# A tuned convolution megakernel: other slots for the pieces of a step, and pair results kept in SBUF for a last stage in eight groups

### What does this kernel compute?

```python
# block 0: convolution whose 3x3 weights depend on the image
pooled = x.mean(axis=(2, 3))
h = relu(pooled @ fc1_w.T)
kern = (h @ fc2_w.T + fc2_b).reshape(B, C, CH)
cw = einsum('bct,otij->bocij', kern, cog_weight)
dyn_w = sigmoid(cw) * weight[None]
x = x + vmap(conv3x3)(_gn(x), dyn_w)          # _gn: group norm of the input, 32 groups

# block 1: deformable convolution with batch norm
om = conv3x3(xn, w_off) + b_off               # xn = _gn(x), 27 channels
dy, dx, m = om[:, :9], om[:, 9:18], sigmoid(om[:, 18:])
sampled = bilinear(xn, py = row + ky + dy, px = column + kx + dx) * m
y = einsum('nckhw,ock->nohw', sampled, w) + b
y = (y - mean) * rsqrt(var + 1e-5) * gamma + beta   # over images and pixels
x = x + relu(y)
```

### What was edited?

Several pieces get another slot. On TensorE the fifth spread goes from slot 6 to 7, the second projection from 3 to 2, the offset taps end in slot 3 instead of 4, the convolution taps are 2, 2 and 5 in slots 5 to 7 instead of 3, 3, 3, and the second small product of a step goes from slot 2 to 4. On ScalarE the row distance comes behind the first column distance (slot 1), the high part of the offsets and others shift by one or two slots, and on VectorE dyn_split goes from slot 3 to 2 and the group norm scales from 6 to 4. The results of all pairs are written to one buffer in SBUF (`y_all`, in `last_mem`), so that their stores, their loads and the waits for both go; the last stage works in eight groups of two pairs instead of four of four. The lines of the branch that isn't taken are left out here.

```diff
--- before.py
+++ after.py
@@ -44,6 +44,8 @@
 HC = TAPS * C // 2
 HALVES = ((0, 5), (5, TAPS))
 YCH = 4
+FQ = 2
+FG = PAIRS // FQ
 YRP = (H // 2) // YCH
 WSCALE1, WSCALE2 = 16.0, 64.0
 EPS = 1e-5
@@ -87,11 +89,22 @@
 
 
 
-SPREAD_AT = {1: 0, 2: 1, 3: 2, 5: 3, 6: 4}
-OFF_TAPS = ((), (0, 3), (1, 4), (6, 2), (5, 7, 8), (), (), ())
+SPREAD_AT = {1: 0, 2: 1, 3: 2, 5: 3, 7: 4}
+DIST_AT = {1: 0, 2: 1, 3: 2, 5: 3, 7: 4}
+ROW_DIST_AT, ROW_TENT_AT, OFFSETS_AT, OFFSET_HIGH_AT, TURN_AT = 1, 1, 4, 7, 6
+Z_OUT_AT = (1, 3)
+RESIDUAL_AT = (0, 0, 0, 0, 0, 0, 0)
+NORM1_AT, A_HIGH_AT = 3, (3, 7)
+NORM2_AT, B_HIGH_AT = 0, (2, 5)
+SIGMOID_AT = (3, 4)
+GATE_AT, SPLIT_AT = 1, 2
+SMALL_AT = (1, 4)
+KERNELS_AT = 3
+SCALE_AT = 4
+OFF_TAPS = ((), (0, 3, 1), (4, 6), (2, 5, 7, 8), (), (), (), ())
 EARLY_CONV_TAPS = ((0,), (3,), (1,), (4, 6), (2,), (5,), (7,), (8,))
-CONV_TAPS = ((), (), (), (), (), (0, 3, 1), (4, 6, 2), (5, 7, 8))
-Z_AT = (0, 3)
+CONV_TAPS = ((), (), (), (), (), (0, 3), (1, 4), (6, 2, 5, 7, 8))
+Z_AT = (0, 2)
 STATS1 = ((0, 5), (0, 6), (0, 7), (1, 1), (1, 3), (1, 5), (1, 6))
 NORM1 = {3: (3, 0), 6: (3, 1), 0: (2, 2), 1: (2, 3)}
 NORM2 = {2: (1, 0), 4: (1, 1), 5: (1, 2), 6: (1, 3)}
@@ -129,6 +142,7 @@
         xn2_d = nc.dram_tensor("x2", (PAIRS, 128, HW), F32, kind="Internal").ap()
         om_d = nc.dram_tensor("offsets", (PAIRS * BANDS, 128, GPX), F32, kind="Internal").ap()
         y_d = nc.dram_tensor("y_own", (PAIRS, PX2, YCH * PX2), F32, kind="Internal").ap()
+
 
         ident = sb("ident", [128, 128])
         grp = sb("grp", [128, 128])
@@ -194,7 +208,7 @@
         yp = sb("yp", [PXP, 2, H // 2, 2, OWN])
         last_mem = sb("last_mem", [128, PAIRS * YCH * PX2])
         g_oh = sb("g_oh", [128, BPX], F16)
-        ysb = sb("ysb", [PX2, 2, YCH * PX2])
+        ysb = sb("ysb", [PX2, YCH * PX2])
         sty = sb("sty", [PX2, PAIRS, 6])
 
         mvy = sb("mvy", [PX2, 2])
@@ -217,8 +231,6 @@
         x_ld = [sem(f"x_ld{i}") for i in range(3)]
         awin_ld = [sem(f"awin_ld{i}") for i in range(2)]
         bwin_ld = [sem(f"bwin_ld{i}") for i in range(2)]
-        y_out = [sem(f"y_out{i}") for i in range(2)]
-        fy_ld = [sem(f"fy_ld{i}") for i in range(4)]
         f_st = sem("f_st")
         block = ctx.enter_context(nc.Block())
 
@@ -254,8 +266,8 @@
             b = g % BANDS
             return range(z_need(b - 1) if b else 0, z_need(b))
 
-        y_all = last_mem[0:PX2, :].rearrange("p (g q n) -> p g q n", g=4, q=4)
-        x1_all = xa[0:PX2, :, :].rearrange("p a n -> p (a n)")[:, 0:PAIRS * YCH * PX2].rearrange("p (g q n) -> p g q n", g=4, q=4)
+        y_all = last_mem[0:PX2, :].rearrange("p (q n) -> p q n", q=PAIRS)
+        x1_all = xa[0:PX2, :, :].rearrange("p a n -> p (a n)")[:, 0:PAIRS * YCH * PX2].rearrange("p (q n) -> p q n", q=PAIRS)
 
 
         g_x2 = xa[:, 0, :]
@@ -275,8 +287,8 @@
             turned_y = Zp[0:PX2, 0:YCH * PXP].rearrange("p (c n) -> p c n", c=YCH)
             return turned_y[:, :, 64 * blk:64 * blk + PXB].rearrange("p c (r w) -> p c r w", w=BLK)
 
-        def result_to(buf, blk):
-            return ysb[:, buf, :].rearrange("p (c r w) -> p c r w", c=YCH, r=2)[:, :, :, BLK * blk:BLK * blk + BLK]
+        def result_to(y, blk):
+            return y.rearrange("p (c r w) -> p c r w", c=YCH, r=2)[:, :, :, BLK * blk:BLK * blk + BLK]
 
         def flat(t):
             return t[:, :, :, :].rearrange("p a k r -> p (a k r)")
@@ -357,14 +369,11 @@
                             sp.dma_start(x1_d[q + 1, :, i, :, c, :].rearrange("r o n -> o r n"),
                                          xa[64 * i:64 * i + OWN, (q + 1) % 3, c * CPX:(c + 1) * CPX]
                                          .rearrange("o (r n) -> o r n", r=YRP)).then_inc(s["x1_st"], 16)
-                if b == 2 and is_pair(q - 1):
-                    sp.wait_ge(s["ysb_a"], 2 * q)
-                    sp.dma_start(y_d[q - 1], ysb[:, (q - 1) % 2, :]).then_inc(y_out[(q - 1) % 2], 16)
                 if g2 is not None:
                     sp.wait_ge(s["om_v"], g2 + 1)
                     sp.dma_start(om_d[g2], om[:, 0:GPX]).then_inc(s["om_st"], 16)
             def x1_back(g, signal):
-                sp.dma_start(x1_all[:, g], x1_d[4 * g:4 * g + 4].rearrange("q r i o c n -> (r i o) q (c n)"))\
+                sp.dma_start(x1_all[:, 4 * g:4 * g + 4], x1_d[4 * g:4 * g + 4].rearrange("q r i o c n -> (r i o) q (c n)"))\
                     .then_inc(signal, 16)
 
 
@@ -375,10 +384,6 @@
                 x1_back(g, s["fx_ld"])
             sp.wait_ge(s["fx_ld"], 64)
 
-            sp.wait_ge(s["ysb_a"], 2 * PAIRS)
-            sp.dma_start(y_d[PAIRS - 1], ysb[:, (PAIRS - 1) % 2, :]).then_inc(y_out[(PAIRS - 1) % 2], 16)
-            for i in range(2):
-                sp.wait_ge(y_out[i], 16 * (PAIRS // 2))
             sp.wait_ge(s["x2_st"], 16 * CHUNKS * PAIRS)
             sp.wait_ge(s["om_st"], 16 * BANDS * PAIRS)
 
@@ -397,22 +402,21 @@
                                              om_d[BANDS * q + b, at:at + PX_ROW + 1, :]).then_inc(s["g_om"], 16)
                     sp.wait_ge(s["g_stat"], 1)
                     sp.sem_clear(s["g_stat"])
-                    sp.dma_start(y_d[q], ysb[:, 0, :]).then_inc(s["g_stored"], 16)
+                    sp.dma_start(y_d[q], ysb[:, :]).then_inc(s["g_stored"], 16)
                     sp.wait_ge(s["g_stored"], 16)
                     sp.sem_clear(s["g_stored"])
                 sp.wait_ge(s["g_om_free"], 1)
                 for g in range(4):
                     x1_back(g, s["g_x1"])
-                sp.wait_ge(s["g_x1"], 64)
+                    sp.dma_start(y_all[:, 4 * g:4 * g + 4], y_d[4 * g:4 * g + 4].rearrange("q p n -> p q n"))\
+                        .then_inc(s["g_x1"], 16)
+                sp.wait_ge(s["g_x1"], 128)
             sp.sem_inc(s["x1_there"], 1)
 
-            sp.wait_ge(s["y_v"], PAIRS * BANDS * RPS)
-            for g in range(4):
-                sp.dma_start(y_all[:, g], y_d[4 * g:4 * g + 4].rearrange("q p n -> p q n")).then_inc(fy_ld[g], 16)
-            for g in range(4):
+            for g in range(FG):
                 sp.wait_ge(s["f_v"], g + 1)
-                sp.dma_start(out[:, 4 * g:4 * g + 4, :], y_all[:, g]).then_inc(f_st, 16)
-            sp.wait_ge(f_st, 64)
+                sp.dma_start(out[:, FQ * g:FQ * g + FQ, :], y_all[:, FQ * g:FQ * g + FQ]).then_inc(f_st, 16)
+            sp.wait_ge(f_st, 16 * FG)
 
         @block.tensor
         def _(pe):
@@ -611,18 +615,18 @@
                         for k in OFF_TAPS[h]:
                             offset_tap(g2, k)
 
-                    if b == 0 and is_pair(q + 1) and h in (1, 2):
-                        (gn2_mean if h == 1 else gn2_var)(q + 1)
-                    if b == 2 and is_pair(q + 3) and h in (1, 2):
-                        (gn1_mean if h == 1 else gn1_var)(q + 3)
-                    if b == 3 and is_pair(q + 3) and h in (1, 2):
-                        (hidden if h == 1 else kernels)(q + 3)
-                    if b in (4, 5) and is_pair(q + 3) and h in (1, 2):
-                        dyn_weights(q + 3, 2 * (b - 4) + h - 1)
+                    if b == 0 and is_pair(q + 1) and h in SMALL_AT:
+                        (gn2_mean if h == SMALL_AT[0] else gn2_var)(q + 1)
+                    if b == 2 and is_pair(q + 3) and h in SMALL_AT:
+                        (gn1_mean if h == SMALL_AT[0] else gn1_var)(q + 3)
+                    if b == 3 and is_pair(q + 3) and h in SMALL_AT:
+                        (hidden if h == SMALL_AT[0] else kernels)(q + 3)
+                    if b in (4, 5) and is_pair(q + 3) and h in SMALL_AT:
+                        dyn_weights(q + 3, 2 * (b - 4) + SMALL_AT.index(h))
                     if is_pair(q + 2):
                         for k in (CONV_TAPS if q >= 0 else EARLY_CONV_TAPS)[h]:
                             conv_tap(q + 2, b, k)
-                    if h == 6 and g2 is not None:
+                    if h == TURN_AT and g2 is not None:
                         turn_offsets(g2)
                     if b == 1 and h == 6 and is_pair(q - 1):
                         turn_result(q - 1)
@@ -791,11 +795,8 @@
 
             def result(q):
                 act.wait_ge(s["yt_pe"], q + 1)
-                if q >= 2:
-                    act.wait_ge(s["sty_v"], q - 1)
-                    act.wait_ge(y_out[q % 2], 16 * (q // 2))
                 for blk in range(2):
-                    f(result_to(q % 2, blk), result_from(blk), ACT.Identity, bias=bias_t[:, :]).then_inc(s["ysb_a"], 1)
+                    f(result_to(y_all[:, q, :], blk), result_from(blk), ACT.Identity, bias=bias_t[:, :]).then_inc(s["ysb_a"], 1)
 
             act.wait_ge(s["zeroed"], 3)
             act.wait_ge(s["zeroed_p"], 2)
@@ -805,18 +806,18 @@
                 first, second = ((q + n[b][0], n[b][1]) if b in n and is_pair(q + n[b][0]) else None
                                  for n in (NORM1, NORM2))
                 for h in range(2 * RPS):
```

(71 more changed lines are left out.)

### What does the profiler show before the change?

The page is one execution under the profiler, slowest core; times in us unless marked ns, Lnnn a source line. Parts: engine busy times, 40 slices in busy tenths (PEclk is TensorE's granted clock), DMA queues, the critical chain, the costliest instruction groups (busy, mean ns, idle before and its releaser), DMA issues.

```text
span 2019.1 us, 118961 instructions; the slowest of 8 cores (1982.2 to 2019.1 us)
## 1 busy us (share of the span) xinstructions
PE 1738.4 (86%) x53926; PEld 1195.9 (59%) x53926; DVE 1505.3 (75%) x2739; ACT 1294.7 (64%) x2276; POOL 674.2 (33%) x601
## 2 busy tenths in 40 slices
PE   4888989898898989998888898989989898898873
PEld 2446666565666666665566666666666666666652
DVE  5547787778877787887677787787777777877775
ACT  3466666666666766676566666676766667656652
POOL 5333333333333333333333333333323333322210
PEclk9778888899988988999798887998888899988895
DMA  5232231222223122222222222232222312211124
GB/s 142 50 108 51 59 86 54 81 59 87 55 63 87 55 83 58 79 64 63 74 60 85 51 63 83 56 85 59 87 54 58 86 55 59 72 37 52 45 81 140
DMA packets 116820, 142.62 MB, mean 71 GB/s; under 512 B 27601, under 2 KB 105361, under 8 KB 114261
## 3 DMA queue, kind: packets, MB, share of 16 engines
q1 hardware_dynamic: 116309, 134.94, 23.5%
HBM read 33.48 MB, written 48.17 MB: 40 GB/s over the span
## 4 chain that ended last, share of the span: by engine, by line
PE 61%; DVE 14%; issue 12%; ACT 10%; DMA 1%; SPq 1%; DVEq 0%; ACTq 0%
PE Vs L579 24%; PE Cv L485 12%; PE Ob L516 10%; PE Db L556 7%; DVE prod L1034 5%; ACT dist L781 3%; DVE rel L1010 3%; ACT xn L721 3%; PE Ob L544 2%; PE Cv L458 2%; PE Zp L533 2%; DVE st L891 2%; ACT xn L706 1%; ACT z L760 1%; PE Cv L447 1%
## 5 line engine op out<-in xcount | busy, mean ns | idle before, releaser
L1034 DVE TENSOR_TENSOR prod<-Vs,wy 120x432 f32<-120x432 f32 x896 | 504.8, 599 | 363.2 <-PE Vs L579 362.3
L579 PE MATMUL Vs<-z,xw 32*56 32x48 f32 x32256 | 703.3, 230 | 46.3 <-issue 43.5
L579 PEld LDWEIGHTS Vs<-z,xw 32*56 32x56 f32 x32256 | 579.3, 143 | 248.5 <-issue 199.9
L1043 DVE TENSOR_REDUCE yp<-prod 120x16 f32<-120x864 f32 x448 | 470.9, 1051 | 11.6
L781 ACT ACTIVATE dist<-Db 128x448 f32<-128x448 f32 (+1 forms) x560 | 278.9, 498 | 162.4 <-PE Db L556 156.0
L485 PE MATMUL Cv<-asp,dw 128*64 128x448 f16 x2520 | 333.6, 372 | 10.7 <-DVE xa L964 4.8
L516 PE MATMUL Ob<-bsp,woff 128*32 128x224 f16 x5376 | 289.9, 309 | 58.9 <-issue 55.2
L789 ACT ACTIVATE xw<-dist 128x448 f32<-128x448 f32 (+1 forms) x560 | 302.2, 540 | 17.8
L1265 POOL TENSOR_TENSOR wy<-wy,mask 120x432 f32<-120x432 f32 x112 | 106.5, 951 | 597.9 <-DVE wy L1020 394.9
L773 ACT ACTIVATE rel<-rel 120x432 f32<-120x432 f32 x112 | 63.2, 564 | 359.7 <-DVE rel L1010 359.7
L556 PE MATMUL Db<-oh,sel 128*64 128x224 f16 x2016 | 225.1, 297 | 76.2 <-ACT dist L781 71.4
(11 more groups left out here) (134 smaller groups left out, 1629.4 us busy)
## 6 DMA issues: line engine op xcount, KB each, us to landing
awin<-asp SPq DMA_DIRECT2D x448, 58.0 KB, 2.1
bwin<-bsp SPq DMA_DIRECT2D x448, 58.0 KB, 2.1
xa<-in_x SPq DMA_DIRECT2D x16, 1568.0 KB, 7.6
x<-xn SPq DMA_DIRECT2D x64, 392.0 KB, 2.8
offsets<-om SPq DMA_DIRECT2D x112, 112.0 KB, 1.7
x_own<-xa SPq DMA_DIRECT2D x128, 24.5 KB
y_own<-ysb SPq DMA_DIRECT2D x16, 196.0 KB, 3.1
xa<-x_own SPq DMA_DIRECT2D x4, 784.0 KB, 9.3
```

The source lines that it names most:

```text
L579: last = mm(dst.rearrange("p (o k r) -> p o k r", o=OWN, k=TAPS)[:, :, k, :], xw[at:at + BC, g % 2, k, PXB * rp:PXB * rp + PXB], z[at:at + ...
L1034: v.tensor_tensor(prod[:, n % 2, i, :, :], Vs[u % 4][0:PXP, 0:m * OWN].rearrange("p (o m) -> p o m", o=OWN), wy[:, g % 2, 2 * rp + i, :, : ...
L1043: v.tensor_reduce(yp[:, q % 2, RPS * b + rp, :, :], prod[:, n % 2, :, :, :], AX.X, ALU.add)\
```

### How fast was the old version?

| | |
|---|---|
| time, median of 3 runs | 2023.34 us (2019.81 to 2025.22) |
| profiled execution | 2020.9 us, span 2019.1 us |
| cores in it | 1982.2 to 2019.1 us, granted clock 0.869 to 0.894 |
| PE busy | 1738.4 us (86%), 53926 matmuls |
| DVE, ACT, POOL busy | 1505.3 (75%), 1294.7 (64%), 674.2 us (33%) |
| chain that ended last | PE 61%, DVE 14%, issue 12%, ACT 10%, DMA 1% |

### Faster or slower?

The edit saved 6.8% of the run time.

The changed kernel took 1883.03 us (median, 1879.96 to 1890.59), the kernel before 2021.57 us: a ratio of 0.932, 95% interval 0.9285 to 0.9356. In the profiled executions the span of the slowest core went from 2019.1 to 1878.9 us, 140.2 us less.

What follows compares the result with a forecast made beforehand. The prediction took TensorE to set the pace where the change acts, its idle time being what could be won. From 2023.3 us it took 42 us of idle time and 8 us at the end: 1973 us, range 1944 to 2010.

Steps and rivals of the forecast that it cites:

- 42 us less idle time on TensorE: TensorE's waits over the span: 45 us less for dist, 15 us less before Ob, 18 us back for small products.
- 8 us at the end: End of the span: without loading the results again, stores start at 1999.7 us and the end is near 2011, 8 us earlier.
- the strongest way to be slower: Clock: denser work granted 0.03 less, TensorE's 1738 us grow by about 60, time near 2033 us; chance of slower 0.07.
- TensorE's wait for ScalarE's dist: Before Db: with the first dist ahead of rel and the fifth spread one slot on, 45 of 71.4 us go.
- The wait before the offset taps: Before Ob in slot 1: three more convolution taps in the previous slot 7 hide VectorE's row work better, 15 us less.
- The later small products: Second half in slot 4, shortly ahead of the convolution needing the same bank: about 0.3 us each time, 18 us back.

### Why was the prediction wrong: it took the clock as a risk, and it was the gain?

The forecast was 1973 us, made of 42 us less idle time on TensorE and 8 us at the end, with a range of 1944 to 2010. The kernel took 1883.03 us, a ratio of 0.932 (0.9285 to 0.9356). The direction was right, the size was not.

**Main cause.** The change keeps TensorE's clock up. On the slowest core the mean granted clock went from 0.869 to 0.940, that is, from about 529 to about 225 us at 1.2 GHz. For the same 53926 matmuls TensorE was busy 1623.8 instead of 1738.4 us. Those 114.6 us are most of the 140.2 us by which the span got shorter; idle time gave the other 25.6. By an estimate from the mean time of each kind of matmul at the full clock, about 100 of the 114.6 are the clock's, and 14 come from matmuls that follow one another more closely at the full clock. Before, 305 of 335 falls of the clock from 1.00 to 0.50, counted on eight cores in the steady part, lay in slots 0 to 3 of the eight of a step, most of them in slot 2, right behind the waits for VectorE's row work and ScalarE's dist. After the change 42 of 132 lay there. In one step of the kernel before, TensorE was busy for 0.60, 0.62 and 0.91 us of three successive microseconds, and then ran at 1.2 GHz for about 7 us.

By the Trainium skill, page "TensorE: Matmul & The Clock Gate", section "A second HAM failure mode: psum-queue depth-cycling", short idle times between groups of matmuls made the clock of another kernel swing between its two levels, as they came often. This case's trace agrees: gaps of 0.54 and 0.46 us stood ahead of the fall described, and the eight cores had 335 falls in 74 steps.

**Which part of the change did it.** Two kinds of move hold the clock up, and each does most of it by itself. With ScalarE's row distance moved behind the first column distance, and nothing else, the kernel took 0.952 of the time before (clocks of 0.917 to 0.936). With TensorE's taps and fifth spread moved, and nothing else, 0.947 (0.932 to 0.948). They don't add: putting the row distance back in the changed kernel gave 0.934 against 0.932. Within TensorE's list the convolution taps alone gave 0.959, and the offset taps alone 0.974.

**The step that failed: what idle time is worth.** The prediction counted a microsecond of TensorE's idle time as one microsecond, took its busy time as unchanged, and put the clock only as the strongest way to be slower ("if denser work is granted 0.03 less", 60 us). It is the other way round here: busy time fell by 114.6 us. Ten short matmuls a step that nothing reads, put where TensorE stood idle, made the kernel before faster, 0.989 (0.9826 to 0.9945), with clocks of 0.907 to 0.929 instead of 0.869 to 0.894 and 11.0 us less busy time for more work. With the row distance moved alone, 20.9 us less idle time came with 82.7 us less busy time. The trace of the kernel before had the sign of it: from 1600 to 1800 us TensorE was busy for 90% of the time, as from 400 to 1000 us, but the clock was 0.95 and not 0.88, and the matmuls came 8% faster. So the denser stretch was granted more and not less; a clock so far below 1 in a kernel with gaps in every step was something to win, and no fixed price.

**The waits.** TensorE's wait for ScalarE's dist was to lose 45 of 71.4 us; it lost 70.7. The wait before the offset taps was to lose 15 us; it lost 9.1. The later small products were to cost 18 us, by 0.3 us each, a size that no row gave; no such price shows (the convolution waited 1.0 us in all for ScalarE's root). The prediction had no term for the idle time before sampling, which grew from 43.5 to 92.5 us with no releaser in the profile. So idle time fell by 25.6 us and not by 42 and 8, and 6.4 of them are the last stage's. That less waiting in all isn't needed for the gain is shown by the offset taps alone: as means over eight cores, idle time went up from 281.8 to 290.3 us and busy time down from 1718.5 to 1655.6.

The traces show what those waits before sampling go with. The profile has a DMA queue of its own for instructions: 426 packets before and after, and 433 in the kernel with 890 matmuls (and as many weight loads) added, so it follows TensorE's count. From 200 to 1800 us on all eight cores of the changed kernel, 1162 of TensorE's 1413 waits of over 0.15 us without a releaser (82%) ended 2.15 to 2.95 us after a packet on that queue had begun; of instants taken every 0.2 us, 20% lie so. Before, it was 518 of 878 (59%, against 18%). That TensorE waits there for its own instructions is likely by this, but no run changed it.

**The end.** Without the results' way to DRAM and back, and with eight groups, the end was to come 8 us earlier. From the last sum to the end of the span it was 31.9 us and is 25.5, so 6.4 us. This term held in the main.

**Left open.** The changed kernel without its row distance move (1887.63 us, 0.934) is 1.2% faster than the kernel with TensorE's taps and fifth spread alone (1910.73 us, 0.947). The last stage explains 6.4 of these 23 us. The rest belongs to the other moved pieces of ScalarE, VectorE and the small products, or to the results staying in SBUF during the steps; these were not run apart. The fifth spread was not run alone either. Whether what counts is only the idle time right ahead of the fall, or also how much work lies around it, is open too: the offset taps alone left as much idle time in all, but took 10.4 us from the wait for dist.

### What carries over to other kernels?

Where the granted clock of a stretch is well below 1 and TensorE has short gaps in every round, find out in which place of the round the clock falls, and either take the gaps away there or bring matmul work there from a denser place: here the busy time won back was over four times the idle time saved. An engine's wait at the head of its list (ScalarE before rel) holds up what stands behind it; pieces whose input is already there belong ahead of it. Such moves don't add up, though: the row distance gave 4.8% alone and nothing measurable once the taps had moved. And after such a change look at the busy time of the same number of matmuls, not only at the idle time.

### What was not expected of the hardware?

- Half rate lasts well beyond the gap: in the step described, gaps of 0.54 and 0.46 us were followed by some 7 us at 0.50 in which TensorE was busy throughout.
- Useless matmuls paid for themselves: 890 more of them on a core, about 45 us of work at the full clock, and 11.0 us less busy time, 1.1% less time.
- TensorE's waits with no releaser go with packets on the instruction queue: in the changed kernel 82% of them end 2.15 to 2.95 us after such a packet began, against 20% of arbitrary instants.
- A third level of the clock, 0.81, shows in three of the traces. With the convolution taps alone it was granted from 195 to 245 us on the slowest core, with TensorE busy for 48.5 of these 50 us.
- The falls that stay are of another sort. In the steps of band 0, where the next pair's input comes in, the change took hardly any away (65 before, 59 after); in all others they went from 270 to 73. In one of band 0, TensorE did nothing for 2.27 us while the DMA engines moved up to 439 GB/s, and the clock fell at 802 us. The profile names no releaser of that wait, but a 16 KB packet on the instruction queue began 2.42 us before its end, as with most waits of this kind. What TensorE waited for wasn't tried. TensorE alone in windows of 1 us (columns as above):

```profile
798.00:799.00 1.00, 0.68 (x22) 1.00 1.00 418
799.00:800.00 1.00, 0.00 (x0) 1.00 1.06 439
800.00:801.00 1.00, 0.05 (x4) 1.00 0.36 151
801.00:802.00 1.00, 1.00 (x47) 1.00 0.03 13
802.00:803.00 1.00, 1.00 (x14) 0.53 0.38 118
803.00:804.00 1.00, 1.00 (x34) 0.50 0.07 13
```
